# One attention-and-experts kernel on one Trainium2 core: homes for all expert tiles, maxima turned as one square, output projection and ScalarE's transfers moved

## The edit

1. All 23 expert tiles get a home of their own: eight in the old buffers, fifteen in the five attention stacks, three in each. The results are added in place, so the eight result buffers go. Of the late gathers six go ahead of the first scatter; each later one goes behind a scatter. The first gather into a stack waits until the attention's last scores are done.
2. The rounds of the experts run once over all 23 tiles, and what VectorE, TensorE and ScalarE do for the late table (and the load of the silu table) stands earlier among them.
3. The maxima lie head by head instead of query half by half, padded with zeros to a square of 128, and are turned by one transpose instead of two; their transfer has 32 rows of 128 numbers instead of 16 of 256.
4. `project_out` goes from slot 7 to slot 0 of the next step, behind that slot's scores; `copy_hidden` goes from slot 0 to slot 1.
5. ScalarE issues the right-hand parts of stack s + 2 in slots 4 to 7 (four of them) and in slots 0 and 1 of the next step (the two others).
6. SP instead of GpSimd waits for the scatters at the end, on one semaphore.

```diff
-                for q in range(NT):
-                    mm = t_.transpose(to[0:2 * NH, q * P:(q + 1) * P],
-                                      max_parts[:, b % 2, q, :, :].rearrange("p a h -> p (a h)"), ident_b[:, :])
-                mm.then_inc(max_turned, 1)
+                t_.transpose(to[:, 0:P], max_parts[:, b % 2, :], ident_b[:, :]).then_inc(max_turned, 1)
...
-                    if h == 7 and there(s - 3):
-                        project_out(s - 3)
+                    if h == 0 and there(s - 4):
+                        project_out(s - 4)
...
-                    if h < 6 and there(s + 2):
-                        if h == 0:
-                            need_parts(act, s + 2)
-                        stack_part(act, s + 2, 1, h)
-                    if h == 0 and there(s - 4):
+                    if h < 2 and s >= 1 and there(s + 1):
+                        stack_part(act, s + 1, 1, h + 4)
+                    if h == 1 and there(s - 4):
                         copy_hidden(s - 4)
...
+                    if h >= 4 and there(s + 2):
+                        if h == 4:
+                            need_parts(act, s + 2)
+                        stack_part(act, s + 2, 1, h - 4)
...
+        def home(n, first, end):
+
+            if n < KEPT:
+                return got[n][:, first:end]
+            r, at = (n - KEPT) // PER_STACK, (n - KEPT) % PER_STACK * ROW
+            return stack_rows[r][:, at + first:at + end]
...
             for n in range(ET):
                 gather(n)
-            scatter(0)
...
-            for n in range(ET, SRING + 1):
+            for n in range(ET, ET + AHEAD):
                 gather(n)
-            for n in range(1, NS):
+            for n in range(NS):
                 scatter(n)
-                if n + SRING < NS:
-                    gather(n + SRING)
+                if n + ET + AHEAD < NS:
+                    gather(n + ET + AHEAD)
...
-            for n in range(ET + 3):
-                tile_round(n, 0, ET)
+            for n in range(NS + 3):
+                tile_round(n)
                 if n == 0:
                     rank_late()
-                if n == 4:
+                if n == 3:
                     table_late()
-
-            pe.wait_ge(experts_found, 2)
-            experts[ET] = expert_of(ET)
-            for n in range(ET, NS + 3):
-                tile_round(n, ET, NS)
...
             late_counts()
-            tile_round(1, 0, ET)
             late_places()
-            tile_round(2, 0, ET)
+            tile_round(1)
             late_hot()
-            tile_round(3, 0, ET)
             late_cols()
+            tile_round(2)
             find_experts(ET, NS, tiles_to[0:1, :])
-            tile_round(4, 0, ET)
+            tile_round(3)
             late_tokens()
-            for n in range(5, ET + 3):
-                tile_round(n, 0, ET)
-            for n in range(ET, NS + 3):
-                tile_round(n, ET, NS)
+            for n in range(4, NS + 3):
+                tile_round(n)
```

More of the change, by code:

```diff
@@ L19 @@
 DK = P // NH
-SRING = 8
+KEPT = 8
+PER_STACK = 3
+AHEAD = 6
 LEFT = (0, 1, 2, 0, 0, 1)
@@ L165, in adaln_ffn @@
         expert_i = sb("expert_i", [1, NS], I32)
-        got = [sb(f"got{r}", [P, ROW]) for r in range(SRING)]
+        got = [sb(f"got{r}", [P, ROW]) for r in range(KEPT)]
         gotT = sb("gotT", [P, 2, NT, P])
@@ L172, in adaln_ffn @@
         actT = sb("actT", [P, 2, NT, P])
-        y_sb = [sb(f"y_sb{r}", [P, T]) for r in range(SRING)]
         consts_made = sem("consts_made")
@@ L254, in adaln_ffn @@
         y_done = sem("y_done")
-        y_out = sems("y_out", SRING)
+        y_out = sem("y_out")
         N_EXPERT_DMAS = 14
@@ L269, in q_count @@
             return {0: 2, 1: 1}.get(b, b + 1)
+        stack_rows = [stack[r][:, :, :, :].rearrange("p a h t -> p (a h t)").bitcast(F32) for r in range(NSTACK)]
+        def home(n, first, end):
[3 more added lines that the diff above has]
+            return stack_rows[r][:, at + first:at + end]
         block = ctx.enter_context(nc.Block())
@@ L331, in iota @@
                        allow_small_or_imprecise_dtypes=True).then_inc(iotas_made, 1)
+            g.memset(max_parts[:, :, :], 0.0).then_inc(zeros_made, 1)
             make_parts(1)
@@ L518, in _ @@
             write_row(B - 1)
+            sp.wait_ge(y_out, 16 * NS)
         @block.tensor
@@ L885, in copy_act, with tile_round @@
                 a.copy(actT[:, n % 2, :, :].rearrange("p k s -> p (k s)"), bank[3][:, 0:2 * P]).then_inc(a_copied, 1)
-            def tile_round(n, first, end):
-                if first <= n < end:
+            def tile_round(n):
+                if n < NS:
                     copy_got(n)
-                if n == 0:
-                    act.wait_ge(gap_exp, B)
-                    a.activation(silu_ready[:, :], gap[:, :], ACT.Silu)
-                if first <= n - 1 < end:
+                if 0 <= n - 1 < NS:
                     silu_of(n - 1)
-                if first <= n - 2 < end:
+                if 0 <= n - 2 < NS:
                     copy_act(n - 2)
-            for n in range(ET + 2):
-                tile_round(n, 0, ET)
-            for n in range(ET, NS + 2):
-                tile_round(n, ET, NS)
+            act.wait_ge(gap_exp, B)
+            a.activation(silu_ready[:, :], gap[:, :], ACT.Silu)
+            for n in range(NS + 2):
+                tile_round(n)
         @block.vector
```

75 lines of the change are left out of this document (35 added, 40 removed).

## The computation

```python
xt = transpose(x, (0, 2, 1))                       # tokens t = 256, width 128
q  = xt @ Wq.T                                     # queries, keys and values are the same q
scores = scale * einsum('bhqd,bhkd->bhqk', qh, qh) # 8 heads of width 16
logits = (scores * cmask + (1 - cmask) * NEG) * rmask
attn   = softmax(logits)
ctx    = einsum('bhqk,bhkd->bhqd', attn, qh)
hidden = transpose(ctx @ Wo.T, (0, 2, 1))          # [16, 128, 256]: 2048 rows of 256
...
logits = einsum('th,eh->te', hidden, router_w)     # 8 experts
expert, weight = best of softmax over the two top logits
act = silu(hidden @ gate_w[e].T) * (hidden @ up_w[e].T)   # inner width 176
out = (act @ down_w[e].T) * weight
return x + out
```

## The kernel as it stood

| | |
|---|---|
| timed executions | 236.2, 236.3, 237.83 us |
| profiled execution | span 250.4 us; no other time of it is given |
| TensorE busy | 222.5 us, 89% of the span |
| VectorE, ScalarE, GpSimd busy | 146.8, 131.8, 114.0 us |
| attention, up to the last output projection | 0 to 161 us |
| expert stage | 161 to 250 us |
| granted clock, mean | 0.962 |

### Its profile

One profiled execution on the slowest core, in us unless ns is written; L12 is line 12 of the kernel. 1 busy time (PEld: TensorE's weight loads), 2 busy tenths in 40 slices (PEclk: granted clock), 3 DMA queues, 4 the chain that ended last, 5 costly groups with the idle time before them and its releaser, 6 DMA issues.

```text
span 250.4 us, 5450 instructions
## 1 busy us (share of the span) xinstructions
PE 222.5 (89%) x1739; PEld 152.6 (61%) x1739; DVE 146.8 (59%) x403; ACT 131.8 (53%) x298; POOL 114.0 (46%) x211
## 2 busy tenths in 40 slices
PE   7989999999999999999999998879954899949960
PEld 6988566665666576656666654647722576727740
DVE  3787957877987888788878767438300132312330
ACT  2431677777777877768778788254211233312410
POOL 4855645643652564255001130441775254744451
PEclk9999999999999999999999999999997599997995
DMA  6785767987769675676542300270455034242110
GB/s 170 179 196 125 202 167 203 277 214 209 210 176 274 172 189 157 161 216 162 133 115 60 103 24 27 73 228 22 127 151 166 9 100 134 72 146 66 43 36 0
DMA packets 44731, 34.39 MB, mean 137 GB/s; under 512 B 5708, under 2 KB 42719, under 8 KB 44704
## 3 DMA queue, kind: packets, MB, share of 16 engines
q1 hardware_dynamic: 26896, 18.77, 27.8%
q0 software_dynamic: 2944, 8.24, 11.3%
q10 hardware_dynamic: 14864, 7.04, 11.0%
HBM read 16.91 MB, written 7.28 MB: 97 GB/s over the span
## 4 chain that ended last, share of the span: by engine, by line
PE 67%; ACT 8%; DMA 5%; issue 5%; SPq 3%; DVE 3%; another core or an unknown queue 3%; ACTq 2%; POOL 1%; POOLq 0%; DVEq 0%
PE bank L714 12%; PE bank L591 10%; PE bank L567 9%; PE bank L579 9%; ACT probs L798 6%; PE bank L733 4%; PE bank L735 4%; PE bank L620 4%; PE bank L532 3%; SPq L431 3%; PE bank L725 2%; PE bank L547 2%; PE bank L705 2%; PE bank L612 2%
## 5 line engine op out<-in xcount | busy, mean ns | idle before, releaser
L930 DVE TENSOR_REDUCE row_max<-bank 128x2 f32<-128x512 f32 x128 | 85.0, 687 | 24.0 <-PE bank L567 23.8
L798 ACT ACTIVATE probs<-bank 128x512 f32<-128x512 f32 x128 | 76.2, 600 | 25.3 <-PE bank L579 22.5
L567 PE MATMUL bank<-stack 96*128 96x256 bf16 x256 | 49.5, 274 | 1.5 <-DMA stack<-parts 1.4
L579 PE MATMUL bank<-stack 99*128 99x256 bf16 x256 | 49.0, 272 | 0.9 <-ACT probs L798 0.5
L391 POOL DMA_INDIRECT out<-y_sb,put_i x23 | 23.1, 1006 | 31.8 <-DVE y_sb L1196 28.2
L591 PE MATMUL bank<-probs,v_sb 128*32 128x256 f32 x512 | 34.3, 385 | 0.2 <-ACT probs L798 0.2
L714 PE MATMUL bank<-gu_sb,gotT 128*128 x92 | 33.8, 492 | 0.0
L567 PEld LDWEIGHTS bank<-stack 96*128 96x128 bf16 x256 | 21.0, 98 | 19.5 <-DVE row_max L930 10.7
L1188 DVE SCALAR_TENSOR_TENSOR act_sb<-silu,got,bank 128x176 f32<-128x176 f32 x23 | 9.1, 397 | 39.9 <-ACT silu L879 27.8
L295 POOL TENSOR_TENSOR qm<-q_sb,cond_all 128x256 f32<-128x256 f32 x15 | 11.1, 738 | 44.6 <-ACT q_sb L783 44.6
L381 POOL DMA_INDIRECT got<-rows_dram,take_i x23 | 22.5, 977 | 17.7 <-DVE take_i L1085 9.4
(11 more groups left out here) (153 smaller groups left out, 302.9 us busy)
## 6 DMA issues: line engine op xcount, KB each, us to landing
stack<-parts SPq DMA_DIRECT2D x96, 64.0 KB, 2.6
stack<-parts ACTq DMA_DIRECT2D x96, 64.0 KB, 2.8
gu_sb<-in_guT SPq DMA_DIRECT2D x8, 352.0 KB, 3.9
rows_dram<-h_sb SPq DMA_DIRECT2D x16, 132.5 KB, 2.3
x_sb<-in_x SPq DMA_DIRECT2D x16, 128.0 KB, 3.7
rows_dram<-in_x SPq DMA_DIRECT2D x4, 512.0 KB, 4.9
cond_all<-in_cond SPq DMA_DIRECT2D x12, 128.0 KB, 4.3
dn_sb<-in_dnT SPq DMA_DIRECT2D x4, 256.0 KB, 3.5
```

The costliest lines, as they stand in the source:

```text
L567: mm = t_.matmul(bank[h % 2][:, q * T:(q + 1) * T], stack[k][0:ROWS, 0, h, q * P:(q + 1) * P], stack[k][0:ROWS, 1, h, :], start=True, stop ...
L579: mm = t_.matmul(bank[2 + h % 2][:, q * T:(q + 1) * T], stack[k][0:ROWS2, 0, h, q * P:(q + 1) * P], stack[k][0:ROWS2, 1, h, :], start=True ...
L798: a.activation(probs[:, h, :, :].rearrange("p k t -> p (k t)"), bank[2 + h % 2][:, 0:NT * T], ACT.Exp, scale=float(DK) ** -0.5).then_inc(e ...
L930: v.tensor_reduce(row_max[:, b % 2, :, h:h + 1], bank[h % 2][:, 0:NT * T].rearrange("p (q k) -> p q k", q=NT), AX.X, ALU.max).then_inc(max ...
```

## Timing with the edit

The edit saved 3.7% of the run time.

The changed kernel takes 229.23 us (four runs, 226.16 to 231.82) against 236.25 us for the kernel before beside it: ratio 0.9631, 95% interval 0.9538 to 0.9724. Two of these four fell in a slower state of the chip, which all ratios leave out; the medians alone would give 0.970. Six more runs beside other runs of before gave 226.25 us (224.84 to 228.3), ratio 0.9608 (0.9558 to 0.9659). The forecast of 228.4 us lies between the two medians.

The account below looks back on a forecast made before the run. The prediction took TensorE as the bound (67% of the chain). From the median: 236.3 - 4.3 - 4.2 + 2.1 + 0.5 - 1.5 - 0.5 = 228.4 us, range 223.0 to 234.0, chance 0.69.

Parts of the forecast that it names:

- Part 1: Attention: output projection a slot later ends TensorE's waits for cx_sb in 11 steps; -4.3 us, bounds 0 and 4.3.
- so nothing waits: VectorE's top-8 in slot 1, delayed by the copy to h_sb, falls beside TensorE's products with the probabilities; no cost.
- Part 2: Attention: maxima turned as one square, 0.32 us in eleven steps and 0.22 in three; -4.2 us, bounds 3.8 and 4.6.
- The Trainium skill's rule: Weight load time grows with columns: square turn would make the sum 2.2 us longer, 230.6; no chance of its own.
- Given back: Attention: with TensorE shorter, some waits for VectorE's maxima come to the front; a quarter of the gain, +2.1 us.
- Ranks: Attention's end: early ranks wait for GpSimd's count, whose chain starts at the later copy to h_sb; +0.5 us.
- Part 3: Expert stage: one pipeline over 23 tiles closes the gap at tile 6; -1.5 us, between 0.7 and 3.1.
- the homes: Expert stage: own homes for the tiles and the earlier gathers themselves, costed at nothing.
- The end: After the last scatter: SP waits, so GpSimd's closing runs beside their landing; -0.5 us, 0 to 2.
- (a): Attention: VectorE and ScalarE become the bound, three quarters of 8.5 us given back; 232.7 us, chance 0.15.
- (b): Expert stage: GpSimd's transfers without a pause bring late completions into timed executions, 15.4 us; 243.8 us, chance 0.09.
- (c): Attention: last right-hand stack parts come late, TensorE waits at each step's start, no gain there; 234.8 us, chance 0.07.

Follow-up runs that it names:

- back_early: out_back with ScalarE's stack transfers also back in slots 0 to 5; 230.47 us.
- out_back: The change with the output projection back in slot 7 and the copy to h_sb back in slot 0; 224.34 us, and 223.33 us once more (_2).
- stack_early: The change with ScalarE's stack transfers back in slots 0 to 5; 231.24 us.
- find_late: The change with VectorE's MAX8 of a step's routing one slot later (slot 2) while steps are full; 227.96 us.
- after_2: The changed kernel once more, nothing altered; 226.25 us.
- before_again: The kernel before, unchanged, profiled again; 237.85 us, span 235.7 us.
- attention_only: The kernel before with only the attention's parts of the change (late projection, one square turn, later ScalarE stack parts); 230.52 us.
- back_poolend: out_back with POOL instead of SP waiting for the last scatters; 224.7 us.

## Afterwards

### Why the prediction came out right

The time was right, the sum partly for the wrong reason. That it comes so near is in part luck. The sum has no cost of the late projection (2.3 to 2.8 us); the 2.1 and 0.5 that it takes back for a shorter step and for the ranks happen to come to as much, 2.6. And the expert stage gained 4.1 where 2.0 was forecast, which the ratios show: they put the change at 8.7 and 9.2 us, the forecast at 7.9.

- **Part 1 (-4.3): the wait went, the gain credited to the wrong edit.** The prediction had the projection's later place cover the wait, with the late transfers only holding the copy early; without them "the projection would wait as before". The four kernels show either edit taking the wait away alone: 2.9 us of waits in back_early, 0.6 in out_back_2, none in stack_early. But only the transfers shorten the step, 8.11 to 7.86; the late projection leaves it (8.14) or, beside the late transfers, lengthens it (8.00). From back_early to the change, which has both, the twelve steps gain 3.3 us and the drain loses 1.25. The sentence "so nothing waits" failed: VectorE waits 8.0 us for h_sb, harmlessly, as find_late shows. And TensorE waits at the seam, which the prediction did not look at because it followed what the projection waits for and not what it separated.
- **Part 2 (-4.2): right in the slot, too large in the sum.** 0.25 in slot 2 itself, 0.29 to 0.30 by the regular steps, where 0.32 was taken; but 2.3 to 2.6 over the twelve steps, because not every step is a regular one. The Trainium skill's rule ("TensorE: Matmul & The Clock Gate", section "LDWEIGHTS (loading the stationary operand)"), by which the wider load would have cost an estimated 80 ns a step, does not show: the load takes 96 ns, as forecast, and slot 2 gained the whole 0.25.
- **Given back (+2.1): right in kind.** VectorE's maxima came to the front, in one place: at nine seams, 0.13 us in seven of them and 0.24 in two, 1.4 us. They came there by the projection's move and not by the shorter step; in out_back the seam is free.
- **Ranks (+0.5): right in place, too small for the drain.** The wait is 0.38 where 0.42 was worked out; two waits for ctx_sb beside it, 0.97 together, were not seen. Against out_back the drain is longer by 1.25.
- **The attention in all:** the forecast was -5.9, its end near 155. The last output projection starts at 155.50 (155.13 in after_2), 5.0 us earlier than in the profile of before and 6.2 earlier than in before_again. The mean of the twelve steps is 8.02 us against 8.50 and 8.56; the 8.6 of the prediction was such a mean, the regular step of before is 8.41.
- **Part 3 (-1.5) and the homes (0): too small.** From attention_only to the change, which differ by the experts, the stage falls from 72.9 to 68.8 us: 4.1, of which the rounds are 2.3 and the end behind the last scatter's issue 1.8. Of the rounds, the seam of tiles 5 and 6 gives 1.0 net: 175.83 - 170.43 = 5.40 against 2.49, less what two quick rounds of 1.49 and 1.62 behind it had made up. The rest is, by the rows, what the prediction costed at nothing: gathers ahead. TensorE and GpSimd in attention_only:

```profile
207.21 0.44 PE L705 MATMUL bank<-ident,got 128*128 128x128 f32 x2 [0.24 <-DMA got<-rows_dram,take_i]
```

```profile
200.59 0.98 POOL L383 DMA_INDIRECT got<-rows_dram,take_i  x1 [0.30 <-issue]
201.87 1.01 POOL L393 DMA_INDIRECT out<-y_sb,put_i  x1 [0.30 <-issue]
203.18 0.97 POOL L383 DMA_INDIRECT got<-rows_dram,take_i  x1 [0.30 <-issue]
```

  There GpSimd needs 2.59 us for a pair (203.18 - 200.59), TensorE 2.49 for a round, so the lead of the gathers shrinks with each tile: the turn stands 3.7 us behind the end of its gather's issue at tile 10 and 2.8 at tile 19. Four rounds, that of tile 9 and three of the last ones, took 3.19, 2.95, 2.73 and 2.55 us, 1.46 more than 2.49 each. In the change the lead at tile 10 and after is 7.5 us and more, and no round is longer than 2.50 from tile 4 on. The prediction had both numbers and saw the danger only for the change; in the profile it read, the silus of tiles 6 to 8 and of 16 and 17 start 2.4 to 7.1 us after their products, ahead of these rounds, and hide them.
- **The end (-0.5): too small, inside its bounds.** From the last scatter's issue to the end are 4.1 instead of 5.6 us, and 1.3 to 1.4 of the difference come from who waits. What fills the 4.1 is the DRAIN of 3.84 us.
- **The rivals.** (a) did not come: VectorE's maxima gave back less than a quarter. (b) fell: 45 us of GpSimd's transfers without a pause, three times the 16 us at which the first profile showed the trouble, and no late completion. Its premise fell too, since the kernel before in before_again issues transfers without a pause from 177.16 to 220.93 and shows none either. (c) fell: one wait for a stack in the stretch from 40 to 130 us is 1.0 us long and is for max_rows. Only in the first steps do loads wait for stack parts, 2.7 us in the change, 1.5 in after_2 and 1.6 in the kernel before.

### What to carry to other kernels

Ask of a moved instruction not only what it waits for, but what stood apart because of it: work between two producers of the same few banks gives the consumer time. Where an edit has several parts that aim at one wait, take each back alone; one of them may do all of the work and another only cost. And a profile with an outlier in one stage hides the smaller waits of that stage, so profile again before pricing it.

### What the runs showed of the hardware

- Two DMA issues under one exponential on ScalarE's queue held the next exponential up: behind a stack part and the maxima's write (0.56 and 0.67 us) it started 0.53 us after its scores had ended, behind the write alone 0.04 (back_early and out_back_2). The profile names TensorE as the releaser in both.
- A wait for a bank's release can stand as "issue" in the profile: nine waits of 0.22 to 0.33 us for L572 in the change, each ending 0.11 to 0.12 us after VectorE's reduction of that bank.
- GpSimd's closing DRAIN ran beside the landing of its last scatters when SP waited for them: 4.0 to 4.1 us from the last issue to the end, against 5.4 with its own wait ahead of the DRAIN, which ended 3.84 us after the issue in one and took 3.84 us behind the wait in the other (out_back_2, back_poolend).
